# First input and first weights in two pieces each, and 14 matmuls on zeros in place of 20, in a two-layer transformer kernel on eight cores

## The chip, the cores and the metric

The kernel runs on all 8 cores of one Trainium2 chip (die 0 holds cores 0 to 3, die 1 cores 4 to 7). Each core takes 4 of the 32 sequences; nothing is exchanged between cores. The metric is the device time in microseconds of the slowest core, as the median of several runs.

## The reference

The input is 32 sequences of 256 tokens with 128 features. Two layers follow, each an attention part and a mixture-of-experts part, and after each part comes a residual addition and a layer norm:

```
x = layernorm(x + L0_attn(x))   # linear attention: 16 heads of 8, elu+1 features, running sums over tokens, 4 memories
x = layernorm(x + L0_ffn(x))    # 8 experts (top 2) + 2 shared, hidden 256, silu(x W1) * (x W3) W2
x = layernorm(x + L1_attn(x))   # causal softmax attention, 8 query heads of 128, one key/value head
x = layernorm(x + L1_ffn(x))    # 32 experts (top 8 of 4 groups) + 1 shared, hidden 64
```

The change lies at the start of `L0_attn`, where the input is projected to keys and values (by tokens) and to queries (by features):

```
q, k, v = (proj(w_q), proj(w_k), proj(w_v))
sq = elu1(q); sk = elu1(k)
kv = einsum('bhsd,bhse->bhsde', sk, v)
```

## The kernel before

A core holds its 1024 tokens as features x tokens in `resid` (128 x 1024) and works in two groups of 512 tokens (`cols(0)`, `cols(1)`), two sequences each. Every engine's program is a set of threads, one for each part of the work, written as Python generators; a string for each engine (`PE_ORDER`, `ACT_ORDER`, `DVE_ORDER`, `POOL_ORDER`, `SP_ORDER`) says which thread takes its next step. So the order on an engine is fixed when the kernel is built, and engines meet at semaphores alone.

In the strings `A` is `a0_first(0)`, the first projections of group 0; `a` its softmax over memories (`a0_factors`), `m` the products with running sums, `q` the queries, `x` the heads and router, `B b n r y` the same for group 1; `F` is one expert projection (`up`), `E` one down projection, `C c u` and `D d v` the softmax attention of layer 1, `W` a chunk of weights that is split, `S` and `R` on SP (SyncE) the storing of routing weights and the loading of their rows, `M` the product of the memories with the output weights, `N` the last norms and results. `w` on PE (TensorE) is a filler: one matmul on zeros into `bank7`. The 128 x 128 zeros are a part of `z_sb`. PE's string holds no `w` before.

Projections keep nearly full fp32 precision by splitting each operand into a rounded part (`hi`, type fp32r) and the rest (`lo`): hi*hi + hi*lo + lo*hi. For the first projection this goes:

- SP loads `resid[:, cols(0)]` (256 KB, L396) and ACT's (ScalarE's) queue loads `wl0_raw` (q, k and v weights, 192 KB, L953), at once.
- ACT rounds `x_hi` (L788) and `wl0_hi` (L792), each in one instruction; DVE (VectorE) subtracts to `x_lo` (L990) and `wl0_lo` (L1092), each in one.
- PE first runs `WARM` = 20 matmuls on zeros (L738; the trace has two records for a matmul of plain fp32, so 40). They wait for one memset alone.
- PE then runs four `x_hi` x `wl0_hi` matmuls, one for each 128 tokens (L451), and then the passes with `x_lo` and `wl0_lo` (L458, L459), closes `bank1` with a matmul that adds a constant one (L460), does the same for `bank2`, and projects the queries (L302 to L304, L467).
- ACT takes exponents (L798), DVE forms `sk` (L1097), the eight products k*v for the running sums (L1106, four for each half of the value features), the queries (L1120) and the sums times queries (L1131, L1134). PE forms the running sums (L486), each of which waits for four of the products or for a bank.

SP issues `early_sb` (constants) only when both first transfers have landed, then group 1's input and the other constants (L399 to L407), then its string.

Of the kernel before, what the change touches and what calls it, by code (L numbers as in the profile page):

```python
# [29 lines left out]
F32 = mybir.dt.float32  # L30
# [55 lines left out]
WARM, FILLERS = 20, 60  # L86
# [11 lines left out]
def phase_of(n):  # L98
# [24 lines left out]
DVE_ORDER = (
    "AAAAAAAqAmagmmaAAaAAmBamaaamaBBBarBxxnBxBxBBxBBnxbnbnbxbxFxFFbFbFbFFbFFFFbFFFyFyFyyyFyFFFFFFyFFFFFFy"
    "FFyFFFFFFFFFFFFFFFFCFFCFFFFFFFCFFFCCFCFFFCCFuCCuCCuuCCCuuCuCFCFCuCuCuCCCuCuCCuuCuFCFuFFFFuuFFFFFFFuF"
    "uuFFDFFDFFFFFFFDFFDFDDFFFDDFvDFFDDvvDFDDvDvDvDvDvDDvDDvDvDFvDDvDDvDvvFFvFFvFFFFFFvFFvvFFFFFFFFFFFFFN"
    "FFFNFFFFFFFFFFFFFFFFFFFFNNNNNN"
)
# [12 lines left out]
def build(nc, xT, w_l0, early, late, second, gate, bias0, w_ffn0, w_ffn1, w_dn0, w_dn1, w_l1, out):  # L141
    ctx = ExitStack()
    with ctx:
# [3 lines left out]
        def sem(name):  # L147
            return ctx.enter_context(nc.semaphore(name))
# [203 lines left out]
        def _(sp):  # L352
# [60 lines left out]
        def _(pe):  # L413
# [27 lines left out]
            def a0_first(g):  # L441
                b0, b1, b2, _ = A0_BANKS[g]
                if g == 0:
                    pe.wait_ge(set_up, 4)
                    pe.wait_ge(wl0_hi_done, 1)
                pe.wait_ge(hi_ready[g], 1)
# [3 lines left out]
                for t, where, o in tiles:  # L450
                    nc.tensor.matmul(where, x_hi[:, o], w_hi, start=(t % 2 == 0), stop=False, skip_group_check=True)  # L451
# [294 lines left out]
        def _(act):  # L746
# [38 lines left out]
            def a0_first(g):  # L785
                b0, b1, b2, _ = A0_BANKS[g]
                act.wait_ge(x_loaded[g], 16)
                nc.scalar.activation(x_hi[:, cols(g)], resid[:, cols(g)], ACT.Copy).then_inc(hi_ready[g], 1)  # L788
                yield
                if g == 0:  # L790
                    act.wait_ge(wl0_loaded, 16)
                    nc.scalar.activation(wl0_hi[:], wl0_raw[:], ACT.Copy).then_inc(wl0_hi_done, 1)  # L792
                    yield
# [686 lines left out]
```

## Time and profile before

| | |
|---|---|
| median of 3 runs | 327.95 us (327.37 to 328.25) |
| the profiled execution, its own time | 327.65 us |
| span of its slowest core (core 2), first to last instruction | 325.9 us |
| spans of the eight cores | 323.6 to 325.9 us |
| PE busy on core 2 | 314.7 us, 97% |
| DVE, ACT, POOL (GpSimd) busy | 67%, 46%, 50% |

The 1.8 us between the profiled execution's time and its span lie outside the first and last instruction. In the trace the names of buffers have lost their numbers: `wl_hi` is `wl0_hi`, `bank` any of eight banks, `scratch` any of the buffers that share one area.

### The profile page before, as it was taken

What the parts mean: (1) busy time and instruction counts of PE and PEld (TensorE: products, weight loads), DVE (VectorE), ACT (ScalarE), POOL (GpSimd) and SP (SyncE); (2) the same over time, 40 slices, a digit from 0 to 9 for tenths busy, and PEclk for the clock granted to TensorE, in tenths of its full rate; (3) what the DMA queues carried; (4) which work ended last, traced back from release to release, by engine and by line L of the source; (5) the groups of instructions that cost most, each with busy time, mean ns of one, the idle gap of its engine ahead of it and who ended that gap; (6) DMA issues with size and microseconds to landing.
All of it is one profiled execution on the core that took longest, in us unless ns stands there. A gap on an engine that the chain in (4) does not pass through costs nothing.

```text
span 325.9 us, 5091 instructions; the slowest of 8 cores (323.6 to 325.9 us)
## 1 busy us (share of the span) xinstructions
PE 314.7 (97%) x1540; PEld 234.6 (72%) x1540; DVE 218.7 (67%) x656; ACT 150.8 (46%) x375; POOL 161.6 (50%) x177
## 2 busy tenths in 40 slices
PE   8989989999999999999999999999999999999991
PEld 8766986659676677888887676688888766766650
DVE  1698996875778587565543679868536378867453
ACT  3327275561433246676675342556765533223310
POOL 0013485663755449673653650756435364087441
PEclk9999999999999999999999999999999999999997
DMA  2780332593100931210000000566000000166401
GB/s 65 218 326 3 92 97 74 67 279 93 32 1 4 219 103 33 64 35 0 5 13 1 2 0 9 179 190 151 2 0 0 4 0 2 38 195 212 112 2 32
DMA packets 13151, 24.07 MB, mean 74 GB/s; under 512 B 2036, under 2 KB 3444, under 8 KB 12868
## 3 DMA queue, kind: packets, MB, share of 16 engines
q1 hardware_dynamic: 12708, 23.41, 26.0%
q10 hardware_dynamic: 416, 0.33, 0.3%
q8 instruction: 13, 0.21, 0.3%
q14 instruction: 14, 0.11, 0.1%
HBM read 23.05 MB, written 0.69 MB: 73 GB/s over the span
## 4 chain that ended last, share of the span: by engine, by line
PE 83%; DVE 9%; issue 2%; ACT 2%; DMA 2%; POOL 1%; DVEq 1%; POOLq 0%; ACTq 0%
PE bank L714 16%; PE bank L302 13%; PE bank L304 12%; PE bank L303 12%; PE bank L658 4%; PE bank L622 4%; PE bank L646 3%; PE bank L548 2%; PE bank L738 2%; PE bank L621 2%; PE bank L660 2%; PE bank L486 2%; DMA raw<-in_w_l 2%; DVE hid L1106 1%; PE bank L529 1%
## 5 line engine op out<-in xcount | busy, mean ns | idle before, releaser
L1384 POOL TENSOR_TENSOR hid<-hid,row_w 128x512 f32<-128x512 f32 x63 | 81.8, 1304 | 58.0 <-DVE hid L1291 43.8
L926 ACT ACTIVATE hid<-bank 128x512 f32<-128x512 f32 x74 | 44.2, 597 | 80.9 <-PE bank L304 50.3
L1285 DVE SCALAR_TENSOR_TENSOR hid<-hid,bank 128x512 f32<-128x512 f32 x74 | 50.5, 682 | 36.5 <-ACT hid L926 36.4
L302 PE MATMUL bank<-x_hi,ffn_hi 128*128 128x512 f32 x148 | 70.2, 474 | 0.4 <-DVE hid L1285 0.2
L714 PE MATMUL bank<-hid,ffn_dn 128*128 128x512 f32 x146 | 69.3, 593 | 0.0
L304 PE MATMUL bank<-x_hi,ffn_lo 128*128 128x512 f32 x148 | 58.2, 394 | 0.0
L303 PE MATMUL bank<-x_lo,ffn_hi 128*128 128x512 f32 x148 | 58.0, 392 | 0.0
L1291 DVE TENSOR_TENSOR hid<-bank,hid 128x512 f32<-128x512 f32 x64 | 44.1, 689 | 4.7 <-PE bank L304 3.1
L1372 POOL TENSOR_TENSOR scratch<-scratch 128x128 f32<-128x128 f32 x64 | 31.1, 508 | 23.3 <-DVE scratch L1267 23.3
L302 PEld LDWEIGHTS bank<-x_hi,ffn_hi 128*128 128x128 f32 x148 | 27.9, 188 | 16.6 <-issue 7.8
L714 PEld LDWEIGHTS bank<-hid,ffn_dn 128*128 128x128 f32 x146 | 26.5, 189 | 18.3 <-issue 14.6
L303 PEld LDWEIGHTS bank<-x_lo,ffn_hi 128*128 128x128 f32 x148 | 27.9, 189 | 9.0 <-issue 5.0
L902 ACT ACTIVATE scratch<-scratch 128x128 f32<-128x128 f32 x64 | 28.4, 447 | 12.0 <-DVE scratch L1255 11.9
L304 PEld LDWEIGHTS bank<-x_hi,ffn_lo 128*128 128x128 f32 x148 | 27.8, 188 | 6.4
L1391 POOL TENSOR_TENSOR ffn_lo<-raw,ffn_hi 128x512 fp32r<-128x512 f32 (+1 forms) x19 | 24.2, 1282 | 14.2 <-ACT ffn_hi L935 14.2
L1361 POOL TENSOR_TENSOR scratch<-scratch 128x512 f32<-128x512 f32 x8 | 10.2, 1280 | 30.3 <-ACT scratch L819 30.3
L913 ACT ACTIVATE scratch<-bank 128x384 f32<-128x384 f32 x32 | 15.5, 484 | 11.8 <-PE bank L646 10.2
L1349 POOL TENSOR_TENSOR rstd<-var_eps,half 128x4 f32<-128x4 f32 x8 | 8.1, 1009 | 25.1 <-DVE var_eps L984 25.1
L658 PE MATMUL bank<-scratch 128*128 128x256 f32 x64 | 19.1, 380 | 0.0
L622 PE MATMUL bank<-scratch 128*128 128x256 f32 x64 | 19.1, 380 | 0.0
L1253 DVE CUSTOM_DVE_ANT_0 scratch<-bank,l_sb 128x128 f32<-128x128 f32 x32 | 9.2, 288 | 13.4 <-PE bank L622 13.0
L935 ACT ACTIVATE ffn_hi<-raw 128x512 fp32r<-128x512 f32 (+1 forms) x19 | 11.7, 620 | 11.7 <-DMA raw<-in_w_ffn 6.9
(192 smaller groups left out, 525.6 us busy)
## 6 DMA issues: line engine op xcount, KB each, us to landing
row_w<-cw_dram SPq DMA_DIRECT2D x64, 128.0 KB, 3.2
raw<-in_w_ffn SPq DMA_DIRECT2D x18, 256.0 KB, 2.9
row_w<-cw_dram SPq DMA_DIRECT2D x16, 256.0 KB, 7.7
ffn_dn<-in_w_dn SPq DMA_DIRECT2D x1, 1280.0 KB, 10.7
raw<-in_w_l SPq DMA_DIRECT2D x3, 384.0 KB, 7.9
ffn_dn<-in_w_dn SPq DMA_DIRECT2D x1, 1088.0 KB, 14.9
late_sb<-in_late SPq DMA_DIRECT2D x1, 696.0 KB, 6.6
resid<-in_xT SPq DMA_DIRECT2D x2, 256.0 KB, 4.9
```

The costliest lines, as they stand in the source:

```text
L302: nc.tensor.matmul(out_, w_hi, m_hi, start=start, stop=False)
L303: nc.tensor.matmul(out_, w_hi, m_lo, start=False, stop=False)
L304: return nc.tensor.matmul(out_, w_lo, m_hi, start=False, stop=stop)
L622: nc.tensor.matmul(SCORE[:, P:SC], qT[:, h % 2, o + P:o + SEQ], kT[:, o:o + SEQ], start=True, stop=True)\
L658: nc.tensor.matmul(ATTN[:, o:o + SEQ], vw[:, 2 * qv, c], pT[:, v % 2, 0:SEQ], start=(v == 0), stop=False, skip_group_check=True)
L714: nc.tensor.matmul(F_ACC[:], ffn_dn[PHASES[i][0]][:, t * P:(t + 1) * P], hid[:, n % HELD, :], start=(t == 0), stop=(n == FIRST_TILE[i + 1] ...
L902: last = nc.scalar.activation(prob[:, r, c], prob[:, r, c], ACT.Exp, scale=-1.0, bias=nm[:, r, b:b + 1], accum_out=rs[:, r, b:b + 1])
L926: nc.scalar.activation(hid[:, n % HELD, :], f_bank(n, 0)[:], ACT.Tanh, scale=0.5).then_inc(th_ready, 1)
L1285: nc.vector.scalar_tensor_tensor(out=h, in0=h, scalar=1.0, in1=f_bank(n, 0)[:], op0=ALU.add, op1=ALU.mult).then_inc(s_ready, 1)
L1291: nc.vector.tensor_tensor(h, f_bank(n, 1)[:], h, ALU.mult).then_inc(h_ready, 1)
L1372: last = nc.gpsimd.tensor_tensor(v, v, rr[:, p % HELD_P, b:b + 1].broadcast_to(v.shape), ALU.mult)
L1384: nc.gpsimd.tensor_tensor(h, h, row_w[:, row, :], ALU.mult).then_inc(w_ready, 1)
```

## The change

- The input of group 0 is loaded as two transfers, one for each sequence (128 x 256, 128 KB each), with a semaphore each; the first weights as k and v (128 KB) and then q (64 KB).
- ACT rounds in four instructions, x of sequence 0, k|v weights, x of sequence 1, q weights, each behind its own transfer.
- The first two of PE's four `x_hi` matmuls wait for the first half and the k|v weights; the third waits for the second half. The query pass waits for the second split of the weights.
- DVE subtracts the k|v weights, then x (still in one piece, behind the second half), then the q weights.
- SP issues `early_sb` behind the first half, and group 1's input behind the q weights.
- `WARM` is 14 instead of 20, and `PE_ORDER` now holds eight `w`: five ahead of the first `A` and three behind it.
- The five strings are written anew as a whole.

```diff
-WARM, FILLERS = 20, 60
+WARM, FILLERS = 14, 60
...
 SP_ORDER = (
-    "WWWWWWWWWWSWRRWRRRRRRWWWSRRRRRRRRWWWWWWWSRRRRRRRRRRRRRRRRSRRRRRRRRRRRRRRRRNN"
+    "WWWWWWWWWWWSWRRRRRRRRWWWSRRRRRRRRWWWWWWWSRRRRRRRRRRRRRRRRSRRRRRRRRRRRRRRNRRN"
...
 PE_ORDER = (
-    "AAAAABaAAMAAaaAAxAABBBxBxxxxxxxxxxBxBbBBBBbxbyxFFFBFBxFFEFEFyFFFEEFFFEFyyFyyyyyyyyFyFFFEEEFFFEyEFFFE"
+    "wwwwwAwwwAAAABaAMAAaAaAAxAABBBxBxxxxxxxxxxBxBbBBBBbxbxyFFFBFBxFFFEFyFFEFEFyyyyyyyyyyFyFFFEFFFEFyFFyF"
...
+            for q in range(SEQS):
+                c = slice(q * SEQ, (q + 1) * SEQ)
+                sp.dma_start(resid[:, c], xT[:, c]).then_inc(x_half_loaded[q], 16)
+            sp.wait_ge(x_half_loaded[0], 16)
             sp.dma_start(early_sb[:], early).then_inc(early_loaded, 16)
+            sp.wait_ge(wl0_loaded[1], 16)
             sp.dma_start(resid[:, cols(1)], xT[:, cols(1)]).then_inc(x_loaded[1], 16)
...
                 if g == 0:
                     pe.wait_ge(set_up, 4)
+                    pe.wait_ge(x_half_ready, 1)
                     pe.wait_ge(wl0_hi_done, 1)
...
                 for t, where, o in tiles:
+                    if g == 0 and t == TILES // 2:
+                        pe.wait_ge(hi_ready[0], 1)
                     nc.tensor.matmul(where, x_hi[:, o], w_hi, start=(t % 2 == 0), stop=False, skip_group_check=True)
...
+                    act.wait_ge(x_half_loaded[0], 16)
+                    nc.scalar.activation(x_hi[:, 0:SEQ], resid[:, 0:SEQ], ACT.Copy).then_inc(x_half_ready, 1)
+                    act.wait_ge(wl0_loaded[0], 16)
+                    nc.scalar.activation(wl0_hi[:, 1:3, :], wl0_raw[:, 1:3, :], ACT.Copy).then_inc(wl0_hi_done, 1)
+                    act.wait_ge(x_half_loaded[1], 16)
+                    nc.scalar.activation(x_hi[:, SEQ:GT], resid[:, SEQ:GT], ACT.Copy).then_inc(hi_ready[0], 1)
+                    act.wait_ge(wl0_loaded[1], 16)
+                    nc.scalar.activation(wl0_hi[:, 0:1, :], wl0_raw[:, 0:1, :], ACT.Copy).then_inc(wl0_hi_done, 1)
...
-            act.dma_start(wl0_raw[:], w_l0).then_inc(wl0_loaded, 16)
+            act.dma_start(wl0_raw[:, 1:3, :], w_l0[:, 1:3, :]).then_inc(wl0_loaded[0], 16)
+            act.dma_start(wl0_raw[:, 0:1, :], w_l0[:, 0:1, :]).then_inc(wl0_loaded[1], 16)
```

Three places in the order are shown, with the line numbers of each kernel (they shift by a few). First PE's program from its start; before:

```order
L738 MATMUL bank<-z_sb 128x128 x20
L451 MATMUL bank<-wl_hi,x_hi 128x256 x4
L458 MATMUL bank<-wl_hi,x_lo 128x256
L459 MATMUL bank<-wl_lo,x_hi 128x256
L458 MATMUL bank<-wl_hi,x_lo 128x256
L459 MATMUL bank<-wl_lo,x_hi 128x256
L460 MATMUL bank<-ones 128x2x128
```

and of the change:

```order
L748 MATMUL bank<-z_sb 128x128 x14
L743 MATMUL bank<-z_sb 128x128 x5
L459 MATMUL bank<-wl_hi,x_hi 128x256 x4
L743 MATMUL bank<-z_sb 128x128 x3
L466 MATMUL bank<-wl_hi,x_lo 128x256
L467 MATMUL bank<-wl_lo,x_hi 128x256
L466 MATMUL bank<-wl_hi,x_lo 128x256
```

Ahead of the first `x_hi` matmul stand 19 matmuls on zeros where 20 stood, and ahead of the first `x_lo` pass 22 where 20 stood.

Second PE's program behind the query projection of group 0, up to the relevance matmuls (L514, L516 before; L524, L526 now); `early_sb,hid` is a running sum of products, `late_sb` the memory product. Before:

```order
L507 MATMUL bank<-early_sb,scratch 2x64
L486 MATMUL bank<-early_sb,hid 128x128 x8
L495 MATMUL bank<-late_sb 128x128 x4
L486 MATMUL bank<-early_sb,hid 128x128 x8
L511 MATMUL bank<-early_sb,scratch 64x2
L514 MATMUL bank<-scratch,early_sb 64x512
```

and of the change:

```order
L517 MATMUL bank<-early_sb,scratch 2x64
L496 MATMUL bank<-early_sb,hid 128x128 x4
L505 MATMUL bank<-late_sb 128x128 x4
L496 MATMUL bank<-early_sb,hid 128x128 x8
L521 MATMUL bank<-early_sb,scratch 64x2
L496 MATMUL bank<-early_sb,hid 128x128 x4
L524 MATMUL bank<-scratch,early_sb 64x512
```

The same matmuls stand there; one running sum moved from ahead of the small transposition (L511, now L521) to behind it.

Third SP's program behind the ten chunks of layer 0's expert weights: `cw_dram` is the store of routing weights, `row_w` the rows read back, `in_w_l` the attention weights of layer 1. Before:

```order
L385 DMA raw<-in_w_ffn 128x512 x10
L357 DMA cw_dram<-cwT 8x512
L385 DMA raw<-in_w_l 128x768
L376 DMA row_w<-cw_dram 128x512 x2
L385 DMA raw<-in_w_l 128x768
L376 DMA row_w<-cw_dram 128x512 x6
```

and of the change:

```order
L387 DMA raw<-in_w_ffn 128x512 x10
L387 DMA raw<-in_w_l 128x768
L359 DMA cw_dram<-cwT 8x512
L387 DMA raw<-in_w_l 128x768
L378 DMA row_w<-cw_dram 128x512 x8
```

The first attention chunk moved ahead of the store, and the second ahead of all eight rows.

## Rows read from the trace of the kernel before

**Rows 1.** The page: busy time of each engine.

```profile
PE 314.7 (97%) x1540; PEld 234.6 (72%) x1540; DVE 218.7 (67%) x656; ACT 150.8 (46%) x375; POOL 161.6 (50%) x177
```

**Rows 2.** PE's busy time in one stretch (stretch, length, busy, clock, DMA, GB/s).

```profile
80.00:130.00 50.00, 50.00 (x202) 1.00 0.26 64
```

**Rows 3.** Spans and granted clock of three cores.

```profile
core 2: 325.9 us, clock 0.993
core 3: 324.4 us, clock 0.993
core 4: 323.6 us, clock 0.997
```

**Rows 4.** Timeline of core 2, its start (start us, us, engine, line).

```profile
1.06 7.66 PE L738 MATMUL bank<-z_sb 128*128 128x128 f32 x40 [1.06 <-DVE minus_one L1334]
6.00 0.63 ACT L788 ACTIVATE x_hi<-resid 128x512 fp32r<-128x512 f32 x1 [3.31 <-DMA resid<-in_xT]
6.54 0.51 ACT L792 ACTIVATE wl_hi<-wl_raw 128x384 fp32r<-128x384 f32 x1
7.27 0.55 DVE L1092 TENSOR_TENSOR wl_lo<-wl_raw,wl_hi 128x384 fp32r<-128x384 f32 x1
8.47 0.73 PE L451 MATMUL bank<-wl_hi,x_hi 128*128 128x256 f32 x4
9.04 0.28 PE L458 MATMUL bank<-wl_hi,x_lo 128*128 128x256 f32 x1
9.16 0.28 PE L459 MATMUL bank<-wl_lo,x_hi 128*128 128x256 f32 x1
```

**Rows 5.** Timeline of core 2, matmuls on zeros in two shorter stretches.

```profile
1.65 4.69 PE L738 MATMUL bank<-z_sb 128*128 128x128 f32 x21
...
8.22 0.50 PE L738 MATMUL bank<-z_sb 128*128 128x128 f32 x3
```

**Rows 6.** Zeros by stretch (length, PE busy, PEld busy, granted clock, DMA, GB/s).

```profile
3.00:6.00 3.00, 3.00 (x16) 3.00 (x16) 1.00 0.39 120
```

**Rows 7.** Timelines of core 4 (three rows) and of core 3.

```profile
1.06 6.14 PE L738 MATMUL bank<-z_sb 128*128 128x128 f32 x40 [1.06 <-DVE minus_one L1334]
4.40 0.63 ACT L788 ACTIVATE x_hi<-resid 128x512 fp32r<-128x512 f32 x1 [1.72 <-DMA resid<-in_xT]
6.95 0.72 PE L451 MATMUL bank<-wl_hi,x_hi 128*128 128x256 f32 x4
...
7.73 0.73 PE L451 MATMUL bank<-wl_hi,x_hi 128*128 128x256 f32 x4
```

**Rows 8.** Chain that ended last, the products (start us, us, what).

```profile
11.94 1.49 DVE hid L1106 x3
```

**Rows 9.** Timeline of core 2, before and at L514.

```profile
18.35 2.02 PE L486 MATMUL bank<-early_sb,hid 128*128 128x128 f32 x16 [0.31 <-DVE scratch L1134]
18.45 0.61 DVE L1134 SCALAR_TENSOR_TENSOR scratch<-bank,scratch 128x128 f32<-128x128 f32 x2
21.18 0.14 DVE L1180 COPY wcol<-bank 64x2 f32<-64x2 f32 x1
21.37 1.07 PE L514 MATMUL bank<-scratch,early_sb 128*64 128x512 f32 x2 [0.88 <-DVE wcol L1180]
```

**Rows 10.** Timeline of core 2: routing store, first attention chunk, its rounding.

```profile
58.78 0.30 SPq L357 DMA_DIRECT2D cw_dram<-cwT  x1
59.84 0.33 SPq L385 DMA_DIRECT2D raw<-in_w_l  x1
64.78 0.85 ACT L935 ACTIVATE wa_hi<-raw 128x768 fp32r<-128x768 f32 x1 [3.06 <-DMA raw<-in_w_l]
```

**Rows 11.** PE's waits over the span (us in total, times, longest).

```profile
PE bank L514 <- DVE wcol L1180: 0.9, 1, 0.9
PE bank L511 <- DVE scratch L1174: 0.6, 1, 0.6
PE bank L302 <- DVE hid L1285: 0.2, 1, 0.2
```

More of the change, by code:

```diff
@@ L122 @@
+    "vFFvFFvvFFFFvFFFFFFNFFFFFFFNN"
 )
 DVE_ORDER = (
[L124 to L127, printed above, removed]
+    "AAAAAAqAmAaAgmamAaAAmBamaaaamBBBarBxxnBxBxBBxBBnxbnbnbxxbFxFFbFbFbFFbFFbFFyFyyyyFyFFFFFFFyFyFFyFFFFF"
@@ L132 @@
+    "DDDDDDDDDFFDFFFFFFFFFNFFFFFFFFFFN"
 )
@@ L235, in build @@
             (P, HELD_P, 2), (P, HELD_P, 2), (P, HELD_P, 2))
+        x_half_loaded, x_half_ready = [sem(f"x_half_loaded{q}") for q in range(SEQS)], sem("x_half_ready")
         x_loaded = [sem(f"x_loaded{g}") for g in range(GROUPS)]
-        wl0_loaded, early_loaded, late_loaded, l1_loaded = (sem(f"{n}_loaded") for n in ("wl0", "early", "late", "l1"))
+        wl0_loaded = [sem(f"wl0_{n}_loaded") for n in ("kv", "q")]
+        early_loaded, late_loaded, l1_loaded = (sem(f"{n}_loaded") for n in ("early", "late", "l1"))
         wl0_hi_done, wl0_split, set_up = sem("wl0_hi_done"), sem("wl0_split"), sem("set_up")
@@ L465, in a0_first @@
                     pe.wait_ge(mw_ready, 1)
+                else:
+                    pe.wait_ge(wl0_split, 2)
                 three_pass(b0[:], wl0_hi[:, 0, :], wl0_lo[:, 0, :], x_hi[:, cols(g)], x_lo[:, cols(g)], stop=False)
@@ L786, in a0_first @@
                 b0, b1, b2, _ = A0_BANKS[g]
-                act.wait_ge(x_loaded[g], 16)
-                nc.scalar.activation(x_hi[:, cols(g)], resid[:, cols(g)], ACT.Copy).then_inc(hi_ready[g], 1)
+                if g == 0:
+                    act.wait_ge(x_half_loaded[0], 16)
[6 more added lines that the diff above has]
+                    nc.scalar.activation(wl0_hi[:, 0:1, :], wl0_raw[:, 0:1, :], ACT.Copy).then_inc(wl0_hi_done, 1)
+                else:
+                    act.wait_ge(x_loaded[g], 16)
+                    nc.scalar.activation(x_hi[:, cols(g)], resid[:, cols(g)], ACT.Copy).then_inc(hi_ready[g], 1)
                 yield
[L790 to L793, printed above, removed]
                 for q, where in enumerate((b1, b2)):
@@ L1087, in a0_first @@
                 b1, b2 = A0_BANKS[g][1:3]
+                if g == 0:
+                    dve.wait_ge(wl0_hi_done, 1)
+                    nc.vector.tensor_tensor(wl0_lo[:, 1:3, :], wl0_raw[:, 1:3, :], wl0_hi[:, 1:3, :].bitcast(F32), ALU.subtract)\
+                        .then_inc(wl0_split, 1)
                 split_lo(1, 0, g)
```

30 lines of the change are left out of this document (15 added, 15 removed).

## Prediction

> **What bounds the kernel now.** I read the page first: PE is busy 314.7 us of 325.9, the next engine 218.7 [rows 1, 3]. A stretch in the middle shows PE busy for 50.00 of 50 us [rows 2], and the list of PE's waits names 0.9, 0.6 and 0.2 us as the largest that other engines cause behind the start [rows 11]. So behind the first stages the time is a sum of matmuls that the change leaves as they are, in whatever order; what it can move is the start of PE's real work and those few waits.
>
> Next the cores. Core 2 takes 325.9 us, core 3 324.4, core 4 323.6 [rows 3]. Their first real matmul (L451) begins at 8.47, 7.73 and 6.95 us [rows 4, 7]. Between cores 3 and 4 the start differs by 0.78 us and the span by 0.8, between cores 2 and 4 by 1.52 and 2.3. A late start is not made good later; at least it is paid in full.
>
> What does the first matmul wait for? On core 2 the input is there at 6.00 us, `x_hi` is rounded by 6.63, `wl0_hi` by 7.05, and the last split ends at 7.82 [rows 4]. L451 begins at 8.47 and L458 at 9.04, so their operands have lain ready for 1.4 and 1.2 us. On core 4 rounding begins at 4.40, and L451 only at 6.95 [rows 7]. Ahead of L451 in PE's queue stand the 40 records on zeros, which run from 1.06 us without a gap [rows 4, 7]. **The bound of the start is the number of matmuls on zeros and their pace, not the transfers.**
>
> The pace: from 1.65 us 21 records take 4.69 us; near 8.3 us three take 0.50 [rows 5]. With about two steps taken off for the last record itself, which overlaps the next (0.42 and 0.275 us), that is 4.27 / 20 = 0.213 us a step, and then 0.225 / 2 = 0.112. The ratio is that of 1.2 and 2.4 GHz, though the granted clock reads 1.00 while the slow ones run [rows 6]. Core 4 had done the same 40 records 1.52 us before core 2. So the pace rises at a time of each core's own, and the slowest core is one where it rises late.
>
> The Trainium skill, TensorE: Matmul & The Clock Gate ("What's actually happening"), says that the warm-up is an amount of time and not a number of matmuls, and that the number of cold ones differs from run to run. The trace agrees: equal work reaches the fast pace at different points on different cores. By that rule fewer zeros alone would not keep the array cold for longer while something runs.
>
> **The change part by part.**
>
> *Zeros.* Ahead of L451 (now L459) stand 14 + 5 = 19 matmuls, 38 records, two fewer. On core 2 it begins 2 x 0.112 = 0.22 us earlier, at 8.25. Its four matmuls take 0.57 us as before (8.47 to 9.04). Then three more zeros, 6 records, 0.67 us. So the `x_lo` pass (L458, now L466) begins at 9.49 and not at 9.04: 0.45 us later, which is four records. Beside that, PE once more goes over from zeros to a rounded operand: four matmuls of L451 behind zeros take 0.57 us where a step from L458 to L459 is 0.12, so such an entry costs 0.57 - 4 x 0.12 = 0.09 [rows 4]. **Term 1: +0.54 us**, on all cores. Bounds: 0.45 if the entry is free, and 4 x 0.213 + 0.09 = 0.94 where the slow pace still holds then. The slowest core was at the fast pace, so I take 0.54.
>
> *Transfers and rounding.* Two transfers where one was, four roundings, DVE's splits in another order: all of it lies beside the zeros. It is felt only if the first half and the k|v weights are rounded later than 8.25 us (7.05 now), or the splits of x and k|v end later than 9.49 (7.82 now). Behind the second half stand a half rounding (at most 0.63) and the split of x (about as long as the 0.55 of the smaller weights, say 0.7), so it may land 1.3 us before 9.49, at 8.2, where the whole lands at 6.00 [rows 4]. A gain from earlier pieces is nothing for the same reason. The zeros are the cover; with it gone the two roundings that L451 needs, 1.05 us in all now, would be halved, a gain of about 0.5. **Term 2: 0**; bounds -0.0 and +0.3 (a second half that lands 2.5 us later than the whole did).
>
> The Trainium skill, DMA: Bandwidth & Descriptors ("Rules for kernel authors"), speaks against this change: small transfers should be joined, since below 64 KB one pays mostly overhead. The q weights alone are at 64 KB. By it the pieces would land later in sum than the whole; with the 2.2 us of room above, the sum stays what it is. No row here shows such a transfer in pieces.
>
> *DVE's chain behind it.* DVE works through products [rows 8], queries and softmax up to the copy of L1180 at 21.18, for which L514 waits, 0.88 us idle [rows 9]. The new string takes these in another order (queries behind two products, the fourth product behind the first sums times queries), but ahead of L1180 stand the same six products, three sums times queries, gates and softmax. So L1180 comes as late behind the first products as now. What moves is on PE: one running sum of those that ended before L511 now stands behind it, directly ahead of L514. It waits for DVE's third sums times queries, which here end at 18.45 + 0.61 = 19.06. Between that and L1180 lie the softmax and two products, 2.1 us; now the softmax and one of the products go ahead of it, 2.1 - 0.5 (a third of the 1.49) = 1.6 us, so it ends at 20.6, and the running sum (half of the 2.02 for two, less overlap, 0.9) at 21.5. L514 starts at 21.5 and not 21.37 [rows 9]. **Term 3: +0.13 us**; bounds 0 and +0.6 (the fourth product now comes a sums step, 0.9 us, later, and the first sum of products, the memory product and the rest queue behind it).
>
> *Later order.* One place is plain. SP stores the routing weights at 58.78, issues the attention chunk at 59.84 and reads rows back beside it; ACT waits for the chunk until 64.78, with tanh steps behind it [rows 10], and PE loses 0.2 us to a tanh's product [rows 11]. Now the chunk stands ahead of the store. It still leaves at 59.84, since it waits for a split of weights, but no rows share the queues with it. The store is about 1.5 us later and the rows more; the first weighted down projection has moved behind the ten steps of `y`, some 8 us of PE work, which makes room. **Term 4: -0.2 us**; bounds -0.4 (twice that wait) and +0.5 (rows late after all). The other moves lie where PE is full [rows 2]; 0, with 0.4 either way.
>
> **Sum:** 0.54 + 0 + 0.13 - 0.2 = +0.47 us. The profiled execution took 327.65 us, with 1.75 outside its span of 325.9; it becomes 328.1, its span 326.4. It lies 0.3 us below the median of the runs shown, so the median goes from 327.95 to 328.4 us. A difference of 0.3%, 1.0 us, is about what a measurement of this kernel can tell from no change.
>
> **The rivals.**
>
> *R1, faster: the new order empties PE's waits.* If the wait for L1180 (0.9) and its like in group 1 (0.6), and the 0.2 of L302, vanish, 1.7 us come back against 0.54: 327.95 - 1.2 = 326.8 us. It is told from no change from 1.5 us given back on. For it: every string was written anew. Against it: the sum of DVE's work ahead of L1180 is the same. Chance 0.10.
>
> *R2, slower: zeros at the slow pace.* If on some core the pace rises only after 8.5 us, the four extra records cost 0.94 and nothing of the forecast's gain remains, with 0.3 for Term 3: 327.95 + 1.25 = 329.2 us. It decides from a rise at about 8.5 us on. For it: the cores seen differ by 1.5 us in this time. Against: core 2 was fast by 8.2. Chance 0.12.
>
> *R3, slower: a new wait by the new order.* The store behind the chunk makes the rows late for the first weighted tiles (+0.5), with Term 3 at its +0.6 and Term 1: +1.6, 329.5 us. It takes both. Chance 0.10.
>
> *R4, the pieces do what they are for:* the first pass starts earlier because transfers were the bound on the slowest core of most runs. Then up to 0.5 us come back against 0.54, and the time is 327.95, no change. The profile has no core where that is so. Chance 0.08.
>
> **How the numbers follow.** The forecast holds 0.60, R1 0.10, R2 0.12, R3 0.10, R4 0.08. 328.4 is that of the likeliest. The range 327.4 to 329.3 takes in R4, R2 and the spread of 0.9 us between the runs, and leaves R1 and R3, 0.2. Faster by over 0.3% is most of R1, 0.08; slower (above 328.95) is most of R2 and R3 and a tail of the forecast, 0.22; the rest, 0.70, is no difference.
>
> **What would show it.** Right: on the slowest core L459 begins behind 38 records with its operands long ready, six records follow, and L466 begins about 0.5 us later than L458 did for the same rise of the pace; the first rounding starts before 6.0 us and nothing comes of it; L524 stands directly behind a running sum with little idle time; later stretches are full. Wrong: PE idle ahead of L459 or L466; L466 before 9.0 us where the pace rises as late as here; new waits of PE over 0.3 us between 60 and 90 us; a span that differs from before by much else than L466 does.

## The result: 330.56 us where 328.4 was forecast, and the profile after

The changed kernel took 330.56 us (median of 6, 329.75 to 331.25), the kernel before 327.85 us (median of 6). The ratio is 1.0077 with a 95% interval of 1.0061 to 1.0093: slower by 2.5 us by this ratio, outside the forecast's range of 327.4 to 329.3. The profiled execution took 331.25 us, with 1.75 outside its span. Over the six executions a core's span is 327.60 us on average; that of the kernel before is 324.8 (324.71 to 324.80 in the sets of runs below, except the first of run 9). So the whole field moved by 2.8 us, not one late core. This mean span, over eight cores and all executions, is the finer measure of the two and is given beside the times below. In a few executions one die ran slower at a lower granted clock; the medians count these, the ratios and mean spans leave them out.

The view by cores (compare [rows 3]):

```profile
core 1: 328.4 us, clock 0.988
core 2: 327.2 us, clock 0.996
...
core 5: 329.5 us, clock 0.992
```

Two rows of the page: PE's busy time (compare [rows 1]), and its granted clock in 40 slices.

```profile
PE 317.4 (96%) x1544; PEld 236.5 (72%) x1544; DVE 219.7 (67%) x657; ACT 151.6 (46%) x377; POOL 161.0 (49%) x177
...
PEclk9979999999999999999999999999999999999998
```

The third digit is new: 7 on core 5. Its windows give the granted clock of that stretch (columns as in [rows 2], with all engines):

```profile
13.20:16.10 2.90, 1.29 (x10) 0.78 (x9) 2.90 (x11) 1.50 (x4) 0.00 (x0) 1.00 0.99 334
16.90:20.30 3.40, 3.40 (x18) 3.40 (x18) 2.66 (x14) 0.60 (x1) 0.00 (x0) 0.50 0.96 322
...
80.00:130.00 50.00, 50.00 (x195) 34.12 (x194) 36.76 (x81) 20.78 (x40) 32.47 (x27) 1.00 0.29 69
```

The clock stood at 0.50, the level of 1.2 GHz (the half clock below), from 16.9 to 20.3 us. Before that PE had been busy 1.29 of 2.90 us. Five cores (1, 4, 5, 6, 7) show such a stretch, none did before. (In the last microseconds of the span every core of every kernel reads 0.50; that is another stretch.)

**The start went as forecast.** Timeline of core 2 (answers to [rows 4]):

```profile
3.87 0.42 ACT L799 ACTIVATE x_hi<-resid 128x256 fp32r<-128x256 f32 x1 [0.70 <-DMA resid<-in_xT]
...
6.81 0.42 ACT L803 ACTIVATE x_hi<-resid 128x256 fp32r<-128x256 f32 x1 [2.22 <-DMA resid<-in_xT]
...
7.87 0.28 DVE L1113 TENSOR_TENSOR wl_lo<-wl_raw,wl_hi 128x128 fp32r<-128x128 f32 x1
...
8.27 0.72 PE L459 MATMUL bank<-wl_hi,x_hi 128*128 128x256 f32 x4
8.84 0.83 PE L743 MATMUL bank<-z_sb 128*128 128x128 f32 x6
9.42 0.37 PE L466 MATMUL bank<-wl_hi,x_lo 128*128 128x256 f32 x1
```

L459 starts at 8.27 (forecast 8.25) behind 38 records, L466 at 9.42 (9.49) with its last operand 1.3 us old. The first rounding came 2.1 us earlier than the whole one did, and nothing came of it. The rounding of the second half began at 6.81, later than that of the whole had at 6.00 on this core; on the mean of the eight cores the two stand at 5.49 and 5.33.

**Behind it two waits grew.** Core 2, PE from 12.6 us on, and what DVE did (compare [rows 8, 9]):

```profile
14.49 0.74 PE L459 MATMUL bank<-wl_hi,x_hi 128*128 128x256 f32 x4 [0.67 <-ACT x_hi L808]
...
16.38 1.16 PE L496 MATMUL bank<-early_sb,hid 128*128 128x128 f32 x8 [0.95 <-DVE hid L1128]
...
21.25 1.13 PE L496 MATMUL bank<-early_sb,hid 128*128 128x128 f32 x8 [0.60 <-DVE scratch L1156]
22.31 1.07 PE L524 MATMUL bank<-scratch,early_sb 128*64 128x512 f32 x2
```

```profile
14.18 0.69 DVE L1128 TENSOR_TENSOR hid<-bank,scratch 128x512 f32<-128x512 f32 x1
14.79 0.41 DVE L1153 TENSOR_TENSOR scratch<-bank,scratch 128x256 f32<-128x256 f32 x1
15.12 0.60 DVE L1156 SCALAR_TENSOR_TENSOR scratch<-bank,scratch 128x128 f32<-128x128 f32 x2
15.64 0.68 DVE L1128 TENSOR_TENSOR hid<-bank,scratch 128x512 f32<-128x512 f32 x1
...
21.63 0.14 DVE L1202 COPY wcol<-bank 64x2 f32<-64x2 f32 x1
```

The same product on core 2 of the kernel before:

```profile
14.33 0.69 DVE L1106 TENSOR_TENSOR hid<-bank,scratch 128x512 f32<-128x512 f32 x1
```

The first running sum needs four products, and the fourth now stands behind the first sums times queries: it ends at 16.32, not 15.02. PE waits 0.95 us for it, where it waited 0.24, and 0.67 us for ACT's rounding of the second group, where it waited 0.21. The copy (L1202) comes 0.45 us later than L1180 did, exactly the start's delay. L524 comes 0.94 later than L514, since it stands behind a running sum that could only begin at 21.25.

On core 5 the same instructions at the half clock:

```profile
16.06 1.37 PE L496 MATMUL bank<-early_sb,hid 128*128 128x128 f32 x8 [0.95 <-DVE hid L1128]
17.22 1.92 PE L505 MATMUL bank<-late_sb 128*128 128x128 f32 x8
18.93 2.60 PE L496 MATMUL bank<-early_sb,hid 128*128 128x128 f32 x16
...
22.83 1.07 PE L524 MATMUL bank<-scratch,early_sb 128*64 128x512 f32 x2
```

From L466 to L524 a core takes 12.31 to 12.33 us before (L458 to L514, all eight), 12.88 to 12.90 after on the three cores without the fall, and 13.72 to 13.73 on the five with it. In each of these groups the cores agree to a few hundredths, though their starts differ by more than 1 us, so this stretch measures a change of order that finely.

The fall is no matter of one execution. A core that has it shows a mean clock of mostly 0.987 to 0.991 over its span, where others read 0.992 or more. Over the six executions of the changed kernel 3.7 of eight cores on average read 0.991 or less; in the runs below that keep DVE's new order at the start (3, 6 and 7) it is 2.5, 5.0 and 3.8, in run 5 and in those with DVE's old start none, but for one core in one execution of the run with 11 zeros and for the first set of run 9.

**And places late in the program.** Core 5 near 203 us: routing weights stored, their rows read back, POOL weights tiles with them.

```profile
203.61 0.33 SPq L359 DMA_DIRECT2D cw_dram<-cwT  x1
...
207.26 0.47 PE L304 MATMUL bank<-x_hi,ffn_hi 128*128 128x512 f32 x1 [0.28 <-DVE hid L1313]
...
210.06 1.27 POOL L1406 TENSOR_TENSOR hid<-hid,row_w 128x512 f32<-128x512 f32 x1 [2.11 <-DMA row_w<-cw_dram]
...
211.39 1.13 PE L724 MATMUL bank<-hid,ffn_dn 128*128 128x512 f32 x2 [0.82 <-POOL hid L1406]
```

The wait for the late rows (L724, for POOL) stands on cores 4 and 5 alone, 0.23 and 0.82 us, or 0.13 on the mean core. The 0.28 us at 207 us (L304, for DVE) stands on all eight. The kernel before has 0.16 to 0.18 us there on all eight; on core 2:

```profile
204.91 0.50 PE L302 MATMUL bank<-x_hi,ffn_hi 128*128 128x512 f32 x1 [0.16 <-DVE hid L1285]
```

And near 297 us: DVE's statistics of a norm, a gate step behind them, and PE.

```profile
295.63 2.60 POOL L1406 TENSOR_TENSOR hid<-hid,row_w 128x512 f32<-128x512 f32 x2
...
297.32 0.93 DVE L1000 TENSOR_SCALAR mv<-mv 128x4 f32<-128x4 f32 x1
...
298.24 0.67 DVE L1307 SCALAR_TENSOR_TENSOR hid<-hid,bank 128x512 f32<-128x512 f32 x1
...
299.06 0.47 PE L304 MATMUL bank<-x_hi,ffn_hi 128*128 128x512 f32 x1 [0.37 <-DVE hid L1307]
```

The next table is a ledger by stretch. For each core it takes the start of PE's records less the time that the records ahead of them need by themselves at the full clock, so that what is left is waiting and the half clock (and, in the last tenths, how matmuls of different shapes follow one another). A column is what a stretch, up to the time in its head, lost against the execution of the kernel before; mean of the eight cores of one execution, in us:

```
stretch (us)      0-L466  L466-L524  -56   -120  -180  -202  -216  -284  -302  end   sum
after              0.38     1.09     0.22  0.06  0.29  0.01  0.64 -0.24  0.52  0.03  3.00
old_until_185     -0.18     0.00     0.00 -0.10  0.01  0.02  0.64 -0.20  0.39 -0.03  0.55
dve_old_start_2    0.03     0.11     0.21  0.07  0.32  0.03  0.70 -0.24  0.59  0.03  1.85
stats_later        0.03     0.12     0.23  0.08  0.31  0.03  0.64 -0.24  0.08  0.01  1.28
```

The first column depends on when the pace rises on each core and so differs by some tenths between executions of one kernel; the others don't, but for 202 to 216 (below).

### The profile page after: what moved, and what is told of

Same layout as the page of the kernel before. It is cut to its first block, busy times and chain, and to the rows that moved or that the text cites. A ratio compares the mean times of both kernels' runs of the same rounds, so it can differ in the third digit from the quotient of the medians.

```text
span 329.5 us, 5103 instructions; the slowest of 8 cores (325.6 to 329.5 us)
## 1 busy us (share of the span) xinstructions
PE 317.4 (96%) x1544; PEld 236.5 (72%) x1544; DVE 219.7 (67%) x657; ACT 151.6 (46%) x377; POOL 161.0 (49%) x177
## 4 chain that ended last, share of the span: by engine, by line
PE 88%; DVE 6%; issue 2%; POOL 1%; ACT 1%; DVEq 1%; POOLq 0%; ACTq 0%
PE bank L724 18%; PE bank L304 13%; PE bank L306 12%; PE bank L305 12%; PE bank L632 4%; PE bank L668 4%; PE bank L496 4%; PE bank L656 3%; PE bank L558 2%; PE bank L631 2%; PE bank L670 2%; PE bank L748 2%; PE bank L539 1%; PE bank L436 1%; DVE hid L1307 1%
## 5 line engine op out<-in xcount | busy, mean ns | idle before, releaser
L1406 POOL TENSOR_TENSOR hid<-hid,row_w 128x512 f32<-128x512 f32 x63 | 81.7, 1306 | 54.6 <-DVE hid L1313 37.0
L304 PE MATMUL bank<-x_hi,ffn_hi 128*128 128x512 f32 x148 | 70.7, 478 | 0.7 <-DVE hid L1307 0.4
L724 PE MATMUL bank<-hid,ffn_dn 128*128 128x512 f32 x146 | 70.1, 594 | 0.8 <-POOL hid L1406 0.8
L304 PEld LDWEIGHTS bank<-x_hi,ffn_hi 128*128 128x128 f32 x148 | 27.9, 188 | 19.1 <-issue 9.0
L724 PEld LDWEIGHTS bank<-hid,ffn_dn 128*128 128x128 f32 x146 | 26.7, 189 | 17.8 <-issue 13.4
```

The source lines that it names most:

```text
L304: nc.tensor.matmul(out_, w_hi, m_hi, start=start, stop=False)
L724: nc.tensor.matmul(F_ACC[:], ffn_dn[PHASES[i][0]][:, t * P:(t + 1) * P], hid[:, n % HELD, :], start=(t == 0), stop=(n == FIRST_TILE[i + 1] ...
L1406: nc.gpsimd.tensor_tensor(h, h, row_w[:, row, :], ALU.mult).then_inc(w_ready, 1)
```

## The experiments

All runs stand against the kernel before in the same set; "before" is its median, or its mean span, there.

**1. Two zeros more, nothing else.**

```diff
-WARM, FILLERS = 20, 60
+WARM, FILLERS = 22, 60
```

> The kernel before with one number changed: 22 matmuls on zeros ahead of the first real one and not 20 (the changed kernel issues 22 in all as well). Theory Z (Term 1, the extra zeros are paid in full at the fast pace): 4 records more, +0.45 us, ratio about 1.0014. Theory K (the zeros cost little themselves, the rest of the loss is the order of the instructions): the same +0.45, and the time stays within 0.3% of before. Rival (a late start shifts later meetings of engines and brings the whole loss, clock fall included): +2 us or more, ratio 1.006 or more.

327.85 us against 327.56: ratio 1.0008 (0.9996 to 1.0020). The ratio alone doesn't tell this from no change; the mean span of a core rose by 0.43 us, 325.20 against 324.77, with a standard error of 0.07. Term 1 stands, the rival falls.

**2. The pieces alone.** The changed code, WARM at 20, all five strings as before (ACT's without one `A`, since the first roundings are one step now).

> The changed kernel with all five order strings of before and 20 zeros ahead, so that only the transfers, the rounding and the waits of the first matmuls are in pieces. Theory (Term 2, the pieces lie beside the zeros): no change, ratio 1.000 within 0.002. Rival (the smaller transfers or the further waits cost something): slower by 0.5 us or more.

327.94 us, ratio 1.0005 (0.9993 to 1.0018), mean span 324.78 against 324.77. The pieces do nothing, for or against: Term 2 stands.

**3. The new order with the zeros of before.** `WARM = 20` and no `w` in PE's string.

> The changed kernel with its new order, but with the 20 zeros of before all ahead of the first real matmul and none between. Theory K (the new order costs most of it, Term 1 only 0.5): +2.0 us against before, ratio about 1.006, and waits at 13 to 16 us and around 205 to 212 us remain. Rival (the two extra zeros and their place bring it all): ratio 1.000 to 1.002.

329.72 us, ratio 1.0060 (1.0044 to 1.0075). Mean span 327.12, 2.35 above before. Most of the loss is the order. One core shows the half clock in the kept trace.

**4. The old start, the new rest.** In DVE's string (PE's and ACT's likewise):

```diff
-    "AAAAAAqAmAaAgmamAaAAmBamaaaamBBBarBxx...
+    "AAAAAAAqAmagmmaAAaAAmBamaaamaBBBarBxx...
```

> As the run with the new order and 20 zeros ahead, but the first 33 steps of DVE, 24 of PE and 18 of ACT stand as before; the rest is the new order. Theory S (the first stage's order brings the waits of 0.7 and 0.9 us and the half clock behind them, and with them most of the loss): 1.0 us or more faster than the run with the new order from the start, no stretch at the half clock behind 15 us. Theory L (the later order brings the loss, the start's is made good in group 1's wait at 47 to 50 us): as slow as that run within 0.5 us, waits around 205 to 212 us remain.

328.63 us, ratio 1.0032 (1.0021 to 1.0043), mean span 325.98, 1.21 above before; no half clock, L466 to L524 in 12.3 to 12.4 us again. So the start's order costs about 0.9 us by the ratios and 1.1 by the mean spans, and the later order 0.9 and 1.2. Each theory had half.

**5. Zeros in PE's idle places.** Three ahead of L459 of group 1 and four ahead of the first running sum, the seven into another bank (`bank4`):

```diff
-    "wwwwwAwwwAAAABaAMAAa...
+    "wwwwwAwwwAAAAwwwBawwwwAMAAa...
```

> The changed kernel with seven more matmuls on zeros, three ahead of the second group's first four matmuls (L459) and four ahead of the first running sum behind them, where PE stands idle 0.7 and 0.9 us at 13 to 16 us. They do no needed work. Theory C (TensorE's fall to the half clock behind these two waits costs the slowest core): no core reads the half clock behind 15 us, the stretch from the x_lo pass (L466) to L524 takes 12.9 us on all cores and not 13.7 on five, and the time is 0.3 to 0.8 us below the changed kernel's: ratio to before about 1.006. Rival (the fall is made good in the second group's wait near 50 us): the same stretch is shorter, and the time stays at ratio 1.0077.

Core 5, PE in the two places:

```profile
13.43 0.83 PE L743 MATMUL bank<-z_sb 128*128 128x128 f32 x6
14.26 0.73 PE L459 MATMUL bank<-wl_hi,x_hi 128*128 128x256 f32 x4
...
15.13 1.16 PE L743 MATMUL bank<-z_sb 128*128 128x128 f32 x8
16.15 1.16 PE L496 MATMUL bank<-early_sb,hid 128*128 128x128 f32 x8
```

No core reads 0.50 again until the last microseconds, and all take 12.88 to 12.90 us from L466 to L524. But the time is 330.36 us (the median of five; 329.98 over the four that the ratio counts), ratio 1.0085 (1.0071 to 1.0100). The clock did as Theory C said and the time of the slowest core did not. The mean span did: it is 2.25 us above before (standard error 0.14), against 2.8 for the changed kernel in another set. That gain of about 0.6 us is what 0.83 us on four or five of eight cores comes to on the mean core, 0.4 to 0.5. So on the mean core the fall looks paid in full; that it lengthens the time of the slowest core isn't shown by these four executions, which lie between 329.39 and 330.87 us.

**6. One weighted down projection later.**

```diff
-...FFFFEDFFFEDDDFF...
+...FFFFDFFEFEDDDFF...
```

> The changed kernel with one down projection on weighted tiles (L724, at 211 us) moved behind the feature turn and two gate or up products, 2 us later on PE. Theory R (on the slowest cores PE waits up to 0.8 us here for POOL, which waits for rows read back from memory, and that is kept to the end): the waits at L724 near 211 us vanish, and the time is 0.5 to 0.9 us below the changed kernel's, ratio about 1.0055. Rival (the rows are late for each tile behind it too, so the wait only moves): same time as the changed kernel, ratio 1.0077.

330.19 us, ratio 1.0080 (1.0067 to 1.0093). L724 waits on no core there, and the ledger's stretch of 202 to 216 us falls from +0.64 to +0.35; the time doesn't show it. The mean span is 2.6 us above before, 0.2 below the changed kernel's 2.8. The size expected was too high: the wait at L724 was 0.13 us on the mean core. In the order of before the same stretch stands at +0.42 and +0.60 in runs 2 and 1, so a part of the +0.64 is how late rows happened to land, which the one execution before had little of. The ledger taken on the other kept traces with the old order there gives 0.3 (run 7), 0.2, 0 and 0 (runs 12 with 14 zeros whole, 14 and 11 in pieces). So the old order's seven stand between 0 and 0.6, 0.2 on average, the new order's near 0.65: the order itself costs about 0.4 us here. Core 0 of run 2 shows the late rows in the old order:

```profile
210.19 1.12 PE L724 MATMUL bank<-hid,ffn_dn 128*128 128x512 f32 x2 [1.29 <-POOL hid L1406]
```

**7 and 8. The later order cut at about 185 and 115 us**, at places where the steps done so far are the same in both orders.

> The changed kernel, new order up to the place that runs at about 185 us, and the order of before from there on, on all queues. Theory L (the new late order costs 1 to 1.3 us, by the rows at 203 to 215 us and a wait at 298 us): 1.0 us or more below the changed kernel, ratio 1.004 or less. Rival (the late waits come of chance in the rows' landing, in either order): within 0.5 us of the changed kernel, ratio 1.006 to 1.008.

329.89 us, ratio 1.0075 (1.0058 to 1.0093): Theory L misses its 1.0 us, though the interval just takes in what run 10 leaves for this part, 1.0059. The mean span is 2.14 us above before, 0.7 below the changed kernel's 2.8. In the kept trace all eight cores show the half clock, which hides a part of the gain.

> The transfers and rounding in pieces, 20 zeros ahead, the order of before up to the place that runs at about 115 us, and the new order behind it. Theory L: the whole loss of the later order is here, +1.0 us, ratio 1.003 as with the old start and the new rest. Rival (the places at 47 to 71 us, which the forecast put at a gain, cost it): ratio 1.000 to 1.001.

329.03 us, ratio 1.0048 (1.0036 to 1.0061), above what either theory said; mean span 1.5 us above before. The loss before 56 us is gone from the ledger, but 0.2 us stand between 56 and 120 us, where the two orders were joined.

**9. DVE's first 33 steps alone as before**, with PE, ACT and the 22 zeros as changed.

> The changed kernel with the first 33 steps of DVE alone as before: the fourth product ahead of the two sums of the first pieces again, the third sums times queries ahead of the softmax, two products and not one ahead of the copy of the weights. PE, ACT and the 22 zeros stay as changed. Theory D (the waits of 0.66 and 0.95 us at 13 to 16 us and the half clock behind them come of DVE's order): the wait ahead of the running sum at 16 us falls from 0.95 to 0.4 us or less, the stretch from L466 to L524 from 12.9 us (13.7 at the half clock) to 12.3 to 12.5, no core at the half clock, and the time is 0.6 to 1.0 us below the changed kernel's, ratio 1.005. Rival (PE's own order, or ACT's rounding moved behind the first exponentials, brings them): stretch and clock as in the changed kernel, ratio 1.0077.

334.96 us against 333.17, ratio 1.0057 (1.0030 to 1.0084). In this set the granted clock was below full in stretches, in the kernel before too. One window of core 0 in the run with pieces and 14 zeros of the same set shows it:

```profile
70.00:80.00 10.00, 10.00 (x61) 9.29 (x61) 4.56 (x7) 1.02 (x2) 2.96 (x3) 0.81 0.25 66
```

So the kernel ran again on another chip:

> The changed kernel with the first 33 steps of DVE alone as before, once more, on a chip whose granted clock stays at 1.00 outside the start. Theory D: ratio 1.004 to 1.006, 0.6 to 1.0 us below the changed kernel (+2.5). Rival (the first stage's waits are made good later, the clock's fall with them): 1.007 to 1.008.

329.50 us, ratio 1.0049 (1.0033 to 1.0065). Core 0:

```profile
14.32 0.73 PE L459 MATMUL bank<-wl_hi,x_hi 128*128 128x256 f32 x4 [0.66 <-ACT x_hi L808]
...
15.36 1.16 PE L496 MATMUL bank<-early_sb,hid 128*128 128x128 f32 x8
...
21.66 1.07 PE L524 MATMUL bank<-scratch,early_sb 128*64 128x512 f32 x2
```

The wait for ACT is still there, the 0.95 us for DVE is gone, no core is at the half clock, and L466 to L524 takes 12.42 us on nearly all. DVE's order at the start is worth 0.9 us (1.0077 less 1.0049) of the 2.5; by the mean spans 1.1 (2.8 less 1.74) of the 2.8.

**10. The old order until 185 us, the new one behind.**

> Pieces, 20 zeros, the order of before until about 185 us and the new order from there. Theory L (what the later order costs is spread: about 0.4 us at 100 to 120, 0.3 at 120 to 180, and the rest behind 185 by rows and by a norm's chain at 298 us): half of old_until_115's loss, +0.6 to +0.9 us, ratio 1.002 to 1.003, with waits of L304 at 296 to 299 us on most cores. Rival (all of it in the rows and the norm's chain): the whole, ratio 1.0045.

328.58 us, ratio 1.0023 (1.0007 to 1.0039), mean span 0.69 us above before, the 0.7 of run 7. Of the waits of L304 near 296 us the kept trace has three, on cores 2, 6 and 7, not most. Core 2, where L1001, usually 0.16 us, takes 1.28:

```profile
294.54 1.28 DVE L1001 TENSOR_SCALAR var_eps<-mv 128x4 f32<-128x4 f32 x1
...
296.56 0.47 PE L304 MATMUL bank<-x_hi,ffn_hi 128*128 128x512 f32 x1 [0.74 <-DVE hid L1307]
```

**11. The norm's statistics behind one gate step**, on top of run 9:

```diff
 DVE near 296 us
-L992 BN_STATS ... L1001 TENSOR_SCALAR var_eps<-mv
 L1307 SCALAR_TENSOR_TENSOR hid<-hid,bank
+L992 BN_STATS ... L1001 TENSOR_SCALAR var_eps<-mv
```

> The changed kernel with DVE's first 33 steps as before and one step more moved: near 296 us the gate step (L1307) now stands ahead of the last but one norm's statistics (L992 to L1001) and not behind them. In the changed kernel L1000 or L1001, 0.17 us elsewhere, takes 0.5 to 1.2 us there and ends within 0.03 us of POOL's weighting (L1406) on six cores; the gate step queues behind it, and PE's L304 waits 0.4 us or more at 299 us. Theory P (DVE is held by POOL's running instruction, and the gate step behind it makes PE wait): the wait of L304 at 296 to 299 us is gone on all cores, the small step is as long as before when it meets POOL, and the time is 0.2 to 0.5 us below the run with DVE's old start alone, ratio about 1.004. Rival (the wait is the gate step's own chain from ACT): the wait stays.

328.86 us, ratio 1.0041 (1.0025 to 1.0057), which doesn't tell it from run 9; mean span 1.47 us above before, against 1.74. The wait of PE, on four cores in run 9 (0.64 to 0.72 us), is gone on all, and 284 to 302 us falls from +0.59 to +0.08. The small step is held for less time, too: it takes 0.22 to 0.75 us on four cores, where it took 0.32 to 1.26 on seven. Core 7, where the small step still meets POOL:

```profile
292.38 3.76 POOL L1406 TENSOR_TENSOR hid<-hid,row_w 128x512 f32<-128x512 f32 x3
...
295.84 0.32 DVE L1000 TENSOR_SCALAR mv<-mv 128x4 f32<-128x4 f32 x1
```

**12. Fewer zeros.** The kernel before with `WARM = 14`, and the pieces with the old order and 14, 17 and 11.

> The kernel before with 14 matmuls on zeros ahead of the first real one and not 20, nothing else changed. Theory Z (the start is bound by the zeros until the operands come late): 12 records less would be 1.35 us at the fast pace, but the x_lo pass can't begin before its splits end, at 7.8 us on core 2 where it began at 9.04, and some first matmuls run at the slow pace; so 0.6 to 1.2 us faster, ratio 0.997. Rival (fewer zeros let the pace rise later or the clock fall again, and real matmuls pay): no faster than before, ratio 1.000 or more.

> Transfers and rounding in pieces, the order of before, and 14 zeros, all ahead of the first real matmul. Theory Z: with the zeros' cover gone the earlier pieces count: the splits end 5.9 to 6.7 us into the span and not 7.8, so the first passes are held by the zeros alone; 1.0 to 1.4 us faster than before, ratio 0.9965, and ahead of the run with 14 zeros and whole transfers. Rival (the slow pace of the array at the start eats it): the real matmuls run at half pace, ratio 0.999 to 1.000, no better than with whole transfers.

> The same with 17 zeros. Theory Z: 6 records less at the fast pace, 0.5 to 0.7 us faster than before, ratio 0.998, half of what 14 zeros give. Rival (the slow pace): ratio 1.000.

In the first set of run 9, with its lowered clock, 332.50, 330.77 and 332.84 us against 333.17: ratios 0.9976 (0.9949 to 1.0003), 0.9934 (0.9903 to 0.9965), 0.9998 (0.9974 to 1.0022). Too loose to rank them, so two again elsewhere:

> Whole transfers, order of before, 14 zeros, once more. Theory Z: 0.8 to 1.2 us faster than before, ratio 0.997, and 0.1 to 0.4 us behind the run with pieces, whose splits end earlier. Rival (pieces matter more than the number of zeros): ratio 0.999 or more.

> Pieces, order of before, 14 zeros, once more. Theory Z: the x_lo pass begins about 1.1 us earlier on the mean core and all of it is kept: 1.0 to 1.3 us faster than before, ratio 0.9965. If the 2.2 us of the throttled chip were a gain of their own: ratio 0.994 or less.

326.71 and 326.72 us against 327.70: ratios 0.9970 (0.9956 to 0.9984) and 0.9969 (0.9954 to 0.9983). Both beat both kernels, the one before by 1.0 us, and the pieces add nothing even here (mean spans 323.68 with them, 323.73 without, 324.80 before). Core 2 with pieces shows why: the second half lands late.

```profile
6.06 0.42 ACT L803 ACTIVATE x_hi<-resid 128x256 fp32r<-128x256 f32 x1 [1.22 <-DMA resid<-in_xT]
...
6.51 0.69 DVE L1007 TENSOR_TENSOR x_lo<-resid,x_hi 128x512 fp32r<-128x512 f32 x1 [1.21 <-ACT x_hi L803]
6.59 0.72 PE L459 MATMUL bank<-wl_hi,x_hi 128*128 128x256 f32 x4
7.12 0.29 DVE L1113 TENSOR_TENSOR wl_lo<-wl_raw,wl_hi 128x128 fp32r<-128x128 f32 x1
```

The last split ends at 7.41. Whole, on core 2 of the other kernel, it ends at 7.41 too (6.86 + 0.55):

```profile
6.86 0.55 DVE L1092 TENSOR_TENSOR wl_lo<-wl_raw,wl_hi 128x384 fp32r<-128x384 f32 x1
7.47 0.38 PE L458 MATMUL bank<-wl_hi,x_lo 128*128 128x256 f32 x1
```

On the mean of the eight cores the last split ends at 6.75 us with pieces and 6.81 whole.

> Pieces, the order of before, 11 zeros. Theory Z: the zeros no longer cover the operands; on late cores L459 or L466 waits for x's second half (split at 7.2 us on core 2 of the run with 14 zeros), so little more is won: ratio 0.995 to 0.997, and the x_lo pass begins at 6.7 to 7.3 us. Rival (the array gets to the fast pace later and real matmuls run at the slow one): ratio 0.998 or more.

326.86 us against 327.58, ratio 0.9995 (0.9974 to 1.0016): the median gains 0.7 us, the interval doesn't tell it from none. Mean span 323.84, 0.9 us below before, so no more than 14 zeros give. In the slowest of its twelve executions (330.04 us) one core read a mean clock of 0.987 and took 328.2 us. L466 begins at 6.7 us in the median core (7.1 with 14 zeros), and on core 3 L459 waits for the second half:

```profile
6.73 0.70 PE L459 MATMUL bank<-wl_hi,x_hi 128*128 128x256 f32 x2 [0.19 <-ACT x_hi L803]
```

## Why the prediction was wrong, step by step

**What bounds the start: right.** The zeros do. Two more cost 0.43 us of mean span, six fewer give back 1.1. (The list behind [rows 11] names two more waits of PE for DVE that the prediction left out, 0.6 us of L727 at the end of the program and 0.6 us of L486 in two parts; the change took away neither.)

**Term 1, zeros, +0.54: right in size.** DVE's first exponent step came 0.45 us later for the same rise of the pace, and run 1 shows 0.43. The pace rose at 7.3 us on core 2, as before (7.2), so R2 didn't come. The Trainium skill, TensorE: Matmul & The Clock Gate ("What's actually happening"), was cited for the warm-up as a time and not a count. The traces agree: the granted clock goes to 1.00 between 3.9 and 7.3 us into the span on every core, with 11 zeros (4.1 to 7.2) as with 14 (4.3 to 6.7), 20 (3.9 to 7.3) and 22 (4.3 to 6.6).

**Term 2, pieces, 0: right**, also in that the second half landed later on core 2 than the whole had, inside the room of 2.2 us. The Trainium skill, DMA: Bandwidth & Descriptors ("Rules for kernel authors"), says that small transfers should be joined. The trace agrees weakly: 6.81 us for the last piece against 6.00 for the whole on core 2, but 5.49 against 5.33 on the mean of eight cores; on the time it did nothing. R4's premise fell with runs 12: uncovered, the pieces still give 0.0 us, where the forecast named 0.5.

**Term 3, DVE's chain, +0.13: the step that failed first.** Its reading was right: the copy moved by the start's delay only, and L524 hangs on a running sum. The sum came at 20.80 in the start's time base and took 1.06 us, where 20.6 and 0.9 had been put: +0.49, inside the bound of 0.6. What it left out stands one sentence further on, in its own bound: "the fourth product now comes a sums step, 0.9 us, later". PE then stands 0.95 us at 16 us, beside the 0.67 us for ACT's rounding, which had moved behind the gates' exponentials and was in no term. On core 2 these idle times are made good, since PE waits for DVE again at 21.25 (0.60 us); but on five cores the clock then fell to 0.50 and L466 to L524 took another 0.83 us. No term and no rival had a fall of the clock behind the start. Run 9 undoes all of it but 0.10 us by DVE's first 33 steps alone.

**Term 4 and the other moves, -0.2 and 0: the larger failure.** Term 4 rests on a misread row. The 0.2 us of L302 in [rows 11] is a single wait, and it stands at 204.91 us (its row is in the section on the result), not behind the attention chunk. What PE waits there, at 67.7 and 71.1 us, is 0.06 and 0.10 us on core 2, 0.09 on core 1 and nothing on the others; these waits did go, and are worth nothing in the mean. The wait that the row did show grew to 0.28 us. For the rest of the program the new order costs about 0.9 us by the ratios and 1.2 by the mean spans (run 4 less run 2), spread over four stretches of the ledger: 0.2 by 56 us, 0.3 from 120 to 180, about 0.4 from 202 to 216, 0.5 from 284 to 302, less 0.24 between the last two. The forecast had put them at zero since "PE is full" in a window of 50 us [rows 2]. That window is as full after (the third row of the windows above); it held none of the waits, and in the stretch from 120 us on, into which it reaches, 0.3 us were lost without any wait of PE over 0.08 us. R3, late rows for weighted tiles, was the right mechanism at the wrong place, at 211 us and not at 68, and it is a small part: 0.13 us on the mean core of the profiled execution.

**The sum.** By ratios: zeros 0.0008, pieces 0.0005, the first stage about 0.0028, the rest about 0.0027, in all 0.0068 where 0.0077 was measured and the intervals are 0.001 to 0.0015 wide each way. By mean spans it closes: 0.43, 0.01, 1.14 and 1.20 us, in all 2.8 of 2.8. Forecast were 0.54, 0, 0.13 and -0.2 us.

**Open.** What makes the 0.3 us from 120 to 180 us wasn't traced to an instruction, nor the 0.2 before 56 us; in the trace of run 4 PE waits no longer in either than in the old order, so it seems to lie in how the matmuls follow one another. Run 7 saved 0.0002 of the ratio where run 10 prices the same part at 0.0018; the intervals allow both, and the mean spans agree on 0.7 us. What the fall of the clock costs the slowest core, and so the time, is open: run 5 took it away, the mean span fell by about 0.6 us, and the time did not tell.

## What to carry to other kernels

A window in which the bounding engine is full says nothing of the places outside it, and a row of summed waits says nothing of where they stand until the timeline is read. Where strings are rewritten for the whole program, list every wait of that engine and every place where another engine has less than a microsecond in hand, and price each. For a chain, ask not only when the instruction that one looks at comes, but what PE does meanwhile: idle time that would be made good can be followed by a fall of the clock first, as on five cores here. And when a cover hides the transfers, take the cover away before splitting what it covers: 14 zeros in place of 20, and nothing else, gave 1.0 us.

## What the runs showed of the hardware

DVE was held by POOL's running instruction. L1000 and L1001, four values a partition, take 0.17 us where POOL rests. Near 296 us of the changed kernel L1000 takes 0.48 to 1.16 us on six cores, and each ends 0.02 or 0.03 us after an L1406 of POOL that had begun before it; in the row above 297.32 + 0.93 is 298.25, and 295.63 + 2.60 is 298.23. In run 10 it ends at 295.82 and POOL at 295.79. The kernel before had it too, unseen, at 80 to 84 us on all eight cores, 0.62 us each; on core 2 POOL ends at 83.48 and DVE at 83.50:

```profile
81.64 1.84 POOL L1391 TENSOR_TENSOR wa_lo<-raw,wa_hi 128x768 fp32r<-128x768 f32 x1 [4.80 <-ACT wa_hi L935]
...
82.88 0.62 DVE L983 TENSOR_SCALAR mv<-mv 128x4 f32<-128x4 f32 x1
```

The Trainium skill, SBUF — State Buffer ("SBUF: two separate sides"), says that a GpSimd instruction and a VectorE instruction in a two-port mode or with two inputs in SBUF take one shared pair of ports as an exclusive lock: whichever starts first has it for the whole instruction, and the other blocks fully. The trace agrees on the hold, to the 0.03 us above; which of the two kinds L1000 is, it doesn't show. What it costs is not the time on DVE but what queues behind: in run 11 the gate step no longer stands behind it, the small step still takes up to 0.75 us, and PE waits on no core. (The hold was shorter there too; the run shows that hold and queue together make the wait, not each by itself.)

The granted clock fell back to 0.50 once more after the start, on five of eight cores; on core 5 behind a stretch with PE busy 1.29 us of 2.90 and no single wait over 0.95 us. With the wait for DVE taken out (run 9 on the second chip), or with zeros in both waits (run 5), no core showed it.
